# Attention core: three banks for the row scores, the transposes in the same ring, the value products in two halves

**Trace summary.** The page is one execution under the profiler, slowest core; times in us unless marked ns, Lnnn a source line. Parts: engine busy times, 40 slices in busy tenths (PEclk is TensorE's granted clock), DMA queues, the critical chain, the costliest instruction groups (busy, mean ns, idle before and its releaser), DMA issues. The chain is left out here.

```text
span 3087.5 us, 36385 instructions
## 1 busy us (share of the span) xinstructions
PE 2362.3 (77%) x11386; PEld 1094.8 (35%) x11386; DVE 2430.3 (79%) x5448; ACT 1554.5 (50%) x2292; POOL 1310.4 (42%) x980
## 2 busy tenths in 40 slices
PE   3688888862997377987987887784688888853995
PEld 1122222241885133333333332232122222242884
DVE  7688888643876679999999999938788888553875
ACT  2166666620664166656656656323266666711663
POOL 3122222136343157777777777724111111144442
PEclk8599999965998589999999999996599999955997
DMA  2223232103574034444444444401100000003674
GB/s 61 97 77 123 85 123 95 46 15 126 194 235 168 29 124 143 143 151 140 144 152 140 143 151 143 150 27 48 42 18 26 18 26 18 2 26 133 221 233 162
DMA packets 120061, 324.09 MB, mean 105 GB/s; under 512 B 32768, under 2 KB 42176, under 8 KB 112960
## 3 DMA queue, kind: packets, MB, share of 16 engines
q1 hardware_dynamic: 108864, 298.84, 28.7%
q0 software_dynamic: 9984, 20.99, 1.8%
q10 hardware_dynamic: 1024, 1.97, 0.2%
HBM read 259.08 MB, written 62.65 MB: 104 GB/s over the span
## 5 line engine op out<-in xcount | busy, mean ns | idle before, releaser
L1633 POOL TENSOR_TENSOR ms_hc<-ms_hs,ms_Cs 128x1024 f32<-128x1024 f32 x256 | 621.8, 2433 | 240.1 <-DVE ms_hs L1607 208.7
L1607 DVE TENSOR_TENSOR_SCAN ms_hs<-ms_dA,ms_psB 128x1024 f32<-128x1024 f32 x256 | 585.3, 2286 | 9.9 <-ACT ms_dA L1529 1.0
L1368 PE MATMUL ms_psY<-ms_hc,identf 128*128 128x512 f32 x1024 | 489.1, 600 | 4.0 <-POOL ms_hc L1633 3.5
L1529 ACT ACTIVATE ms_dA<-ms_delta,ms_negA 128x1024 f32<-128x1024 f32 x256 | 292.3, 1145 | 252.4 <-DVE ms_hs L1607 252.0
L578 ACT ACTIVATE f0c_probs<-f0c_ps 128x512 f32<-128x512 f32 x576 | 306.6, 601 | 213.4 <-PE f0c_ps L504 213.1
L578 ACT ACTIVATE f1c_probs<-f1c_ps 128x512 f32<-128x512 f32 x576 | 306.7, 601 | 202.6 <-PE f1c_ps L504 202.4
L1602 DVE TENSOR_TENSOR ms_psB<-ms_psB,ms_du 128x1024 f32<-128x1024 f32 x256 | 310.0, 1211 | 1.2
L487 PE MATMUL f1c_ps<-f_KS,f_QS 48*128 48x512 bf16 (+3 forms) x768 | 219.4, 348 | 84.8 <-DVE f1c_mx L598 49.8
L487 PE MATMUL f0c_ps<-f_KS,f_QS 48*128 48x512 bf16 (+3 forms) x768 | 219.5, 348 | 84.7 <-DVE f0c_mx L598 50.3
L1358 PE MATMUL ms_psB<-ms_bc,sel 96*128 96x512 bf16 x512 | 156.1, 387 | 145.4 <-DVE ms_hs L1607 143.5
L411 POOL TENSOR_SCALAR_AFFINE_SELECT f1c_probs<-f1c_probs 128x512 f32<-128x512 f32 x128 | 78.9, 634 | 444.0 <-ACT f1c_probs L578 444.0
(11 more groups left out here) (414 smaller groups left out, 4354.7 us busy)
## 6 DMA issues: line engine op xcount, KB each, us to landing
ms_Cs<-c_rows SPq DMA_DIRECT2D x256, 512.0 KB, 3.6
f_experts<-expert_parts SPq DMA_DIRECT2D x46, 1536.0 KB, 7.2
token_rows<-f0c_zero SPq DMA_DIRECT2D x64, 272.0 KB, 2.4
expert_parts<-f0c_parts SPq DMA_DIRECT2D x8, 1536.0 KB, 6.8
f0m_xt<-token_rows SPq DMA_DIRECT2D x23, 272.0 KB
f1m_xt<-token_rows SPq DMA_DIRECT2D x23, 272.0 KB, 2.8
f_QS<-q_parts SPq DMA_DIRECT2D x128, 48.0 KB
f_QS<-q_parts SPq DMA_DIRECT2D x192, 32.0 KB
```

What stands on the lines that cost most here:

```text
L1368: ins = pe.matmul(psY[:, hf], net.identf[:, :], hc[k % HCR][:, hf], start=(n == 0), stop=(n == NS - 1), skip_group_check=True)
L1529: act.activation(dA[k % DAR][:, :], delta[c][:, :], ACT.Exp, scale=negA[:, c, n:n + 1]).then_inc(s_da, 1)
L1607: dve.tensor_tensor_scan(hs[k % HSR][:, way], dA[k % DAR][:, way], psB[k % 2][:, way], 0.0, ALU.mult, ALU.add).then_inc(s_sc, 1)
L1633: pool.tensor_tensor(hc[k % HCR][:, :], hs[k % HSR][:, :], Cs[k % CR][:, :], ALU.mult).then_inc(s_hc, 1)
```

**Old kernel.**

| | us |
|---|---|
| median of 3 runs | 3090.4 (3089.6 to 3091.73) |
| profiled execution | 3089.34, span 3087.5 |
| first row score, first core | starts at 111.5, the last at 598.7 |
| first row score, second core | starts at 2180.3, the last at 2667.4 |
| busy over the span: TensorE, VectorE, ScalarE, GpSimd | 2362.3, 2430.3, 1554.5, 1310.4 |
| exponentials of one core (line 578), busy | 306.6 |
| row scores of one core (line 487), busy | 219.5 |
| value products of one core (line 518), busy | 154.5 |

**Reference program.**

```python
Q = (xr @ Wq).reshape(B, S, N_HEADS, D_K).transpose(0, 2, 1, 3)
Q = Q.reshape(B, N_GROUPS, HPG, S, D_K)
K = (xr @ Wk).reshape(B, S, N_GROUPS, D_K).transpose(0, 2, 1, 3)
V = (xr @ Wv).reshape(B, S, N_GROUPS, D_K).transpose(0, 2, 1, 3)
scores = jnp.einsum('bghsd,bgtd->bghst', Q, K) / jnp.sqrt(jnp.float32(D_K))
mask = jnp.triu(jnp.full((S, S), -1000000000.0, dtype=scores.dtype), k=1)
attn = jax.nn.softmax(scores + mask, axis=-1)
out = jnp.einsum('bghst,bgtd->bghsd', attn, V)
```

**Change tried.** The bank of the transposes joins the ring of the row scores, which has three banks now. A table numbers all turns of the ring, row-score fills, transposes of maxima and of units, in the order in which both engines go through them, and two semaphores (written, read) serve all three kinds. VectorE takes a transpose at the place in its order at which TensorE makes it, not two or three slots later. The value products of a fill are done in two parts: a fill with one tile of keys is cut at the middle of its columns (four of nine fills; the two of the first tile of keys stay whole), a fill with two tiles of keys is cut between them (three fills). The first part stays at the old place, the second comes two slots later, except at the end of a unit.

```diff
+    TURN_A, TURN_O, TURN_B, TURN_P = 3, 9, 21, 27
+    ROWS = 3
-        masked, cmask = sb("masked", [P, 2, BANK]), sb("cmask", [P, BANK])
+        masked, cmask = sb("masked", [P, ROWS, BANK]), sb("cmask", [P, BANK])
-        ps1 = [pb(f"ps1_{k}", [P, BANK]) for k in range(2)]
+        ps1 = [pb(f"ps1_{k}", [P, BANK]) for k in range(ROWS)]
-        psT = pb("psT", [P, BANK])
-        psR = psT[0:LVL * 2 * TB, 0:P // 2].bitcast(BF16)
+        def rounds():
+            number = {}
+            for J in range(LEAD):
+                for m in range(PAIR):
+                    number["fill", J, m] = len(number)
+                    if J and m == 3:
+                        number["maxima", J - 1] = len(number)
+            for u in range(NUNIT + 1):
+                for q in range(SLOTS):
+                    J = 2 * u + LEAD + q // PAIR
+                    if q in (TURN_A, TURN_B) and 2 * u + 2 + (q == TURN_B) < NPAIR:
+                        number["maxima", 2 * u + 2 + (q == TURN_B)] = len(number)
+                    if q in (TURN_O, TURN_P) and u:
+                        number["unit", u - 1, int(q == TURN_P)] = len(number)
+                    if u < NUNIT and J < NPAIR:
+                        number["fill", J, q % PAIR] = len(number)
+            return number
...
-                n = 2 * len(P1) * J + m
+                n = number["fill", J, m]
-                if n >= 2:
-                    pe.wait_ge(s_p1r, n - 1)
-                bank = ps1[n % 2]
+                if n >= ROWS:
+                    pe.wait_ge(s_p1r, n - ROWS + 1)
+                bank = ps1[n % ROWS]
...
+            def halves(f):
+                if len(P2[f]) == 2:
+                    return [P2[f][0:1], P2[f][1:2]]
+                j, s0, s1, c = P2[f][0]
+                if j == 0:
+                    return [P2[f], []]
+                mid = (s0 + s1) // 2
+                return [[(j, s0, mid, c)], [(j, mid, s1, c + mid - s0)]]
-            def values(u, f):
+            def values(u, f, half):
...
-                for j, s0, s1, c in P2[f]:
+                for j, s0, s1, c in halves(f)[half]:
...
             def turn_maxima(J):
+                n = number["maxima", J]
                 pe.wait_ge(s_nb, J + 1)
-                if J >= 5:
-                    pe.wait_ge(s_on, J - 4)
-                elif J:
-                    pe.wait_ge(s_ntc, J)
+                pe.wait_ge(s_p1r, n - ROWS + 1)
...
             def turn_unit(u, half):
+                n = number["unit", u, half]
                 pe.wait_ge(s_ev, u + 1)
-                pe.wait_ge(s_ntc, min(2 * u + 4 + half + 1, NPAIR))
...
+                pe.wait_ge(s_p1r, n - ROWS + 1)
...
+                    if q % HPG == 1 and q > 2 * HPG and u < NUNIT:
+                        if halves(q // HPG - 2)[1]:
+                            values(u, q // HPG - 2, 1)
                     if q % HPG == HPG - 1:
                         if q > HPG and u < NUNIT:
-                            values(u, q // HPG - 1)
+                            values(u, q // HPG - 1, 0)
                         elif q < HPG and u:
-                            values(u - 1, NF - 1)
+                            values(u - 1, NF - 1, 0)
+                            values(u - 1, NF - 1, 1)
+                    if q == SLOTS - 1 and u < NUNIT:
+                        values(u, NF - 2, 1)
...
@@ VectorE, each unit @@
                 for q in range(SLOTS):
+                    if q == TURN_A and 2 * u + 2 < NPAIR:
+                        copy_maxima(2 * u + 2)
+                    if q == TURN_O and u:
+                        norm_unit(u - 1, 0)
+                    if q == TURN_B and 2 * u + 3 < NPAIR:
+                        copy_maxima(2 * u + 3)
+                    if q == TURN_P and u:
+                        norm_unit(u - 1, 1)
                     J = 2 * u + LEAD + q // PAIR
                     if J < NPAIR and u < NUNIT:
                         reduce_fill(J, q % PAIR)
-                    if q == READ_A and 2 * u + 2 < NPAIR:
-                        copy_maxima(2 * u + 2)
...
```

More of the change, by code:

```diff
@@ L339, in attn_core @@
     s_nml = [sem(f"maxima_loaded{k}") for k in range(2)]
-    s_p1f, s_p1r, s_p2f, s_ex = sem("rows_scored"), sem("rows_reduced"), sem("keys_scored"), sem("exp_done")
-    s_pvf, s_ev, s_oT, s_on = sem("values_met"), sem("unit_copied"), sem("unit_turned"), sem("unit_normed")
-    s_nb, s_tr, s_ntc = sem("maxima_split"), sem("maxima_turned"), sem("maxima_copied")
+    s_p1f, s_p1r, s_p2f, s_ex = sem("rows_scored"), sem("rows_read"), sem("keys_scored"), sem("exp_done")
+    s_pvf, s_ev, s_nb = sem("values_met"), sem("unit_copied"), sem("maxima_split")
     s_nst, s_ch, s_mk = sem("maxima_stored"), sem("core_chain"), sem("later_keys_cleared")
@@ L350, in attn_core @@
     LEAD, PAIR = 3, 2 * len(P1)
-    TURN_A, READ_A, TURN_O, READ_O, TURN_B, READ_B, TURN_P, READ_P = 3, 5, 9, 12, 21, 23, 27, 30
+    TURN_A, TURN_O, TURN_B, TURN_P = 3, 9, 21, 27
+    ROWS = 3
     with ExitStack() as ctx:
@@ L362, in attn_core @@
         oT = sb("oT", [P, S])
-        rec = sb("rec", [P, 4, HPG, 1])
+        rec = sb("rec", [P, 2, 4, HPG, 1])
         if prepare:
@@ L376, in pass1_turn, with turned_maxima @@
             return 1 - m % 2, m // 2
+        def rounds():
[15 more added lines that the diff above has]
+            return number
+        number = rounds()
+        def turned_maxima(n):
+            return ps1[n % ROWS][0:LVL * 2 * TB, 0:P // 2].bitcast(BF16)
         def diagonals(*fills):
@@ L417, in maxima @@
                 k = j % 2
-                sp.wait_ge(s_ntc, j + 1)
+                sp.wait_ge(s_p1r, number["maxima", j] + 1)
                 if j >= 2:
@@ L506, in pass2 @@
                 ins.then_inc(s_p2f, 1)
-            def values(u, f):
-                b, g = divmod(u, GROUPS)
[L511 to L515, removed]
-                for j, s0, s1, c in P2[f]:
+            def halves(f):
[7 more added lines that the diff above has]
+            def values(u, f, half):
+                b, g = divmod(u, GROUPS)
+                if half == 0:
+                    pe.wait_ge(s_ex, SLOTS * u + HPG * (f + 1))
+                    if diagonals(f):
+                        pe.wait_ge(s_mk, TB * u + diagonals(*range(f + 1)))
+                    if f == 0 and u:
+                        pe.wait_ge(s_ev, u)
+                for j, s0, s1, c in halves(f)[half]:
                     for hu in range(HPG):
@@ L520, in values @@
                                         skip_group_check=True)
-                ins.then_inc(s_pvf, 1)
+                if half == 1 or not halves(f)[1]:
+                    ins.then_inc(s_pvf, 1)
             def turn_maxima(J):
+                n = number["maxima", J]
                 pe.wait_ge(s_nb, J + 1)
-                if J >= 5:
-                    pe.wait_ge(s_on, J - 4)
-                elif J:
-                    pe.wait_ge(s_ntc, J)
-                pe.transpose(psR, nb[:, J % 2, :, :].rearrange("p l c -> p (l c)"), net.identb[:, :]).then_inc(s_tr, 1)
+                pe.wait_ge(s_p1r, n - ROWS + 1)
+                pe.transpose(turned_maxima(n), nb[:, J % 2, :, :].rearrange("p l c -> p (l c)"), net.identb[:, :]).then_inc(s_p1f, 1)
             def turn_unit(u, half):
+                n = number["unit", u, half]
                 pe.wait_ge(s_ev, u + 1)
-                pe.wait_ge(s_ntc, min(2 * u + 4 + half + 1, NPAIR))
-                if 2 * u + 4 + half >= NPAIR and (u or half):
-                    pe.wait_ge(s_on, 2 * u + half)
+                pe.wait_ge(s_p1r, n - ROWS + 1)
                 for i in range(4):
                     c = (4 * half + i) * P
-                    ins = pe.transpose(psT[:, i * P:(i + 1) * P], oT[:, c:c + P], net.identf[:, :])
-                ins.then_inc(s_oT, 1)
+                    ins = pe.transpose(ps1[n % ROWS][:, i * P:(i + 1) * P], oT[:, c:c + P], net.identf[:, :])
+                ins.then_inc(s_p1f, 1)
             for J in range(LEAD):
@@ L582, in _ @@
                         if u >= 2:
-                            act.wait_ge(s_oT, 2 * (u - 1))
+                            act.wait_ge(s_p1f, number["unit", u - 2, 1] + 1)
                         act.activation(oT[:, :], psO[:, :], ACT.Copy).then_inc(s_ev, 1)
@@ L591, in reduce_fill @@
                 h2, f = pass1_turn(m)
-                n = PAIR * J + m
+                n = number["fill", J, m]
                 dve.wait_ge(s_p1f, n + 1)
@@ L596, in reduce_fill @@
                     if t1 == (i + 1) * P:
-                        ins = dve.tensor_tensor_reduce(masked[:, n % 2, c:c + w], ps1[n % 2][:, c:c + w], cmask[:, BANK - w:BANK],
+                        ins = dve.tensor_tensor_reduce(masked[:, n % ROWS, c:c + w], ps1[n % ROWS][:, c:c + w], cmask[:, BANK - w:BANK],
                                                        1.0, -3.0e38, ALU.add, ALU.max, top)
                     else:
```

(24 more changed lines are left out.)

**Predicted.** VectorE and TensorE together were taken to hold the attention core's steady stretch. Some 84% of VectorE's 113.8 us of waits for row scores, 96 us, was to go: 3090.4 - 96 = 2994 us, between 2976 and 3030.

**Effect.** The edit saved 2.6% of the run time.

The changed kernel took 3011.1 us (median of 4 runs, 3010.0 to 3012.0) beside 3091.1 us for the kernel before on the same chip: a ratio of 0.9741, 95% interval 0.9728 to 0.9754, 80 us less. The profiled execution took 3012.0 us with a span of 3010.1 us.

The account below looks back on a forecast made before the run.

Parts of the forecast that it names:

- Wait for row scores as the most to be won: Attention core, run twice: VectorE's idle time ahead of its row maxima, 113.8 us in all; some 84%, 96 us, was to go.
- a ring of three to hold two maxima: Between TensorE and VectorE: three banks hold two maxima, about 0.68 us each, beside the one being read.
- Unchanged clock, taken for granted: Steady attention core: not stated in the prediction, whose sum has no term for TensorE's clock.
- VectorE's own work doesn't shrink.: VectorE in the attention core: its work stays the same, so the 113.8 us of waits are the most to be won.
- TensorE not really full: Attention core: TensorE, busy 121.06 of 140 us, has room, since one slot's key and row scores overlap, starting 0.01 us apart.
- The gap: TensorE's value products, 1.06 us in one go with nothing new scored; halving and separating them cuts this to about 0.5 us.
- The rival: TensorE's 121 of 140 us is true work, extra matmuls lengthen it; some 10 us lost, 3100 us; slower: 0.03.
- a transpose holds up the scores behind it: Ring on TensorE: a transpose waiting for its bank holds up the key scores behind it; within the 3100 us case, no own size.

**Why the prediction was right, and where its sum was off.**

**The main cause is the third bank.** VectorE, which takes the row maxima, and TensorE, which writes the row scores, held each other up through two banks; with three, VectorE nearly always finds a filled one. VectorE's waits for row scores fell from 113.8 to 61.3 us, and went up to 132.4 us when the changed kernel was given two banks again. That one edit gave 3120.5 us, 109 us more than the change. Undoing the halving alone left 61 of the 80 us (3029.7 us); halving on the kernel before brought 7.5 us (3082.9). The prediction named both parts and the right wait, and forecast 2994 us where 3011.1 were measured.

**Wait for row scores as the most to be won: 113.8 us, of which 84% was to go.** This term was mis-sized: 52.5 us went (113.8 to 61.3), 46%. The prediction took a ring of three to hold two maxima of 0.68 us beside the one being read. At a unit's start it doesn't: the transposed maxima take a turn and hold 0.20 us of VectorE's work, the last fill's two halves run together for 1.07 us, and the first fill's products wait for ScalarE's copy. This costs VectorE 0.51 + 0.65 us in each unit at the full clock. With the transpose moved ten slots on and the last half one slot on, the first of these waits was gone and such a unit took 26.98 us instead of 27.70, so the place is shown; which of the two moves did it is not. In 11 of the 26 steady units (timed from one of ScalarE's copies of the sums to the next, 13 in each core) TensorE's clock fell, and there the waits are 3.0 to 3.4 us instead of 1.16. As an estimate, that is 22 of the 61.3 us: without the falls some 75 us, 66%, would have gone.

**Unchanged clock, taken for granted.** The profile before showed the granted clock at 1.00 throughout the steady core, and the sum kept it there without saying so. After the change it falls to 1.2 GHz in short stretches. Against the 27.70 us of a unit at the full clock the 26 steady units have 14.1 us too much in the first core and 11.8 in the second, 26 us, together more than the 17 us by which the forecast was missed. Some 22 of them are the waits just named, so the two losses overlap and are not to be added. As an estimate, 3011 - 26 gives 2985 us without these stretches. That the clock can take this much was shown with the transpose and the last half moved as above: 3052.5 us, with steady units at a clock of 0.83 to 1.00, and 3006.9 us with all of them at 1.00 once every second row score from slot 8 on was done twice, though its units then hold more work.

The Trainium skill (TensorE: Matmul & The Clock Gate, section "A second HAM failure mode: psum-queue depth-cycling") tells of a kernel that cycles PSUM banks, where short idle times between groups of matmuls make the clock swing between its two levels. The trace agrees that it swings here: by the waits of the first core's steady stretch TensorE stood idle for VectorE up to 1.4 us at a time, at each of the 26 transposes of maxima. The kernel before cycled banks too, its longest such wait was 1.0 us, and it stood at 1.00. But with the changed kernel's ring cut to two banks the longest was 1.0 us as well, and the clock fell (0.85 to 1.00 in a unit). Neither part of the change is needed for a fall: with three banks and the products in one go units stood at 0.91 and took 29.7 us, with the halving alone on two banks at 0.95 and 31.1 us. What sets the fall off stays open: slices of 2 us with TensorE busy 0.96 and 1.24 us came before falls, slices with 1.14 and 1.17 us did not, and filling TensorE with the doubled row scores in the changed kernel as it is brought more falls (3086.2 us).

**"VectorE's own work doesn't shrink."** It did a little: 26.57 to 26.01 us in a unit at the full clock, 2430.3 to 2414.0 us over the span, though the mean of one maximum stayed at 486 and 683 ns. Busy time counts overlapping instructions once, and back-to-back ones overlap: four maxima in a row took 2.48 us, four times the mean is 2.73. So of the 3.12 us that a unit gained at the full clock (30.82 to 27.70), 2.56 came from idle time and 0.56 from this. Over the profiled span of both kernels, 77.4 us shorter, 52.5 us are the waits for row scores, 16.4 this, and 8.5 VectorE's other idle time. That 80 us lie so near the forecast 96 is therefore in part luck: the waits fell 43 us short, and more than half of that came back through terms which the sum had at nothing.

**TensorE not really full.** This held: the pairs of scores still start together, and VectorE's waits fell although TensorE got 16 more matmuls a unit. The gap was to shrink to about 0.5 us; a half of 256 columns takes 0.64 us instead of the whole fill's 1.06, and in a unit at the full clock the products' busy time rose from 9.60 to 10.66 us. The rival, that TensorE's busy 121 us in a stretch of 140 are true work, is refuted by its own busy time: 26.48 us a unit before, 24.05 after at the full clock, with more matmuls in it. The part of it that a transpose holds up the scores behind it is real: ahead of the 26 transposes of the first core TensorE stood 33.0 us. What that costs with three banks was not measured by itself; with two, a unit with the transposes in the ring took 0.86 us more than one with a bank of their own (30.88 and 30.02 us).

**What to carry to other kernels.**

Where two engines each show idle time that the other ends, look at the depth of the ring between them before shortening work on either side; here one more bank was worth 61 us, and cutting the long run of products 7.5 us without that bank and 19 us with it. Count a ring's depth in the reader's time, not in turns: a turn that holds a tiny item covers almost nothing, so don't put it right ahead of a long run of the writer (moving both apart took 0.72 us off a unit at the full clock). Read the granted clock for each repeat of the inner loop, since a tighter loop can lose on the clock what it gains in waits; two kinds of repeats with the same instructions are the sign.

**What the runs showed of the hardware.**

TensorE's granted clock fell to half in short stretches within units in which it was still busy most of the time, for instance from 254 and from 268 us in the changed kernel. The same instructions took 27.7 us in units with a clock of 0.98 to 1.00 and 29.9 to 30.2 us in units near 0.90. Moving one transpose and four value products made the falls come in 22 of 26 units (most at a clock of 0.83, 30.7 us), and 14 superfluous runs of row scores on top removed them all (28.45 us); the same 14 runs without those moves doubled the time at half clock, from 73 to 147 us over both cores. The kernel before, with 30.82 us a unit, stood at 1.00 in all its steady units.
